# Third layer of a four-layer graph network: adding the gathered source rows to the expansion on VectorE instead of by TensorE's identity product

## The chip, the cores and the metric

The kernel runs on one core of a Trainium2 chip. A core has TensorE (PE), VectorE (DVE), ScalarE (ACT), GpSimd (POOL) and SyncE (SP), each with a queue of its own, which it works through in order; they meet in semaphores. The metric is device microseconds (us) of one execution, the median of several.

## The reference

A graph with 3125 nodes of 256 features and 53125 edges, sorted by destination, goes through four layers with a residual sum around each. The one that matters here is the last (numbered 3 from 0, the reference's `_L3_gnn_ref`), an attention with 8 heads of 32 features:

```python
x_l = (x @ W_l + b_l).reshape(n, H, C)
x_r = (x @ W_r + b_r).reshape(n, H, C)
x_j = x_l[src]
g = jax.nn.leaky_relu(x_r[dst] + x_j, NEG_SLOPE)
alpha = jnp.einsum('ehc,hc->eh', g, att) + jnp.log(edge_attr)[:, None]
ex = jnp.exp(alpha - segment_max(alpha, dst)[dst])
alpha = ex / (segment_sum(ex, dst)[dst] + 1e-16)
out = segment_sum(x_j * alpha[..., None], dst)
```

So each edge needs the row of its source plus the row of its destination, through a leaky rectifier, times `att`, summed over the 32 features of each head: its 8 scores.

## The kernel before

The edges are padded to 416 tiles of 128, one edge per partition. Layer 3's projections are written to DRAM (`XLD` holds x_l and, in 8 further columns, 0.2 times its product with `att`; `XRD` holds x_r). Then `stage_flash3` walks over the tiles in **pairs** (t, t+1), 16 tiles to a **chunk** of 8 pairs, and all engines follow one order that is written out by hand.

- **GpSimd** gathers `x_l[src]` for one tile at a time by indirect DMA (line 1803) into a ring `G` of 48 tiles. The first 48 are gathered in the stage before. A slot is refilled when TensorE has used it (semaphore `gathered`). After the last gather it adds the layer's bias to X (line 1807).
- **SyncE** loads, for each tile, the 128 rows of x_r from the first destination on (`XR`), and rows of indices that ScalarE turns into one-hot matrices `OT` and `OH`.
- **TensorE**, per pair: with `G` and the identity it writes the gathered rows of both tiles into a PSUM bank `Z` (line 2076), and adds the destination rows by two products of `OT` with `XR` (line 2081, the *expansion*, semaphore `summed`). There are three banks `Z`; a bank is free again when VectorE has read it (`bent`). Then, for the pair 32 tiles back, it sums the weighted rows by destination into a bank `SUM` (lines 2093 and 2095, `gathered`). In four of the eight pairs, at u = 1, 2, 4 and 6 (u counts the pairs of a chunk from 0), it first transposes an intermediate of the chunk's serial scan (lines 2053, 2056, 2057, 2060, and 2063 to 2066 at u = 6), and waits for VectorE to have it.
- **VectorE**, per pair, in this order: `keep` and `join` (lines 2002 and 2008, 3 columns each, the joins between neighbouring tiles of the sum), `weigh` (2015, rows of G times weights, in place, 30 tiles back), `score` (1924, the sum over each head's 32 features, one pair back), `bend` (1916, max(Z, 0) times att into `R`), and one piece of the serial scan over the chunk before (`chain`, lines 1932 to 1978) at u = 0 to 5. At u = 6 and 7 there is none.
- **ScalarE** builds the one-hot matrices, copies the sums from PSUM (line 1872) and takes the exponential once per chunk.

`bend`, its order and the expansion before:

```python
e.wait_ge(summed, t + 2)
e.scalar_tensor_tensor(R[...], Z[...], 0.0, bc_mid(att[:, :], 2), ALU.max, ALU.mult).then_inc(bent, 2)
...
keep(b); weigh(n); join(b); score(t - 2); keep(b + 1); bend(t); join(b + 1); chain(c, r)
```

Of the kernel before, what the change touches and what calls it, by code (L numbers as in the profile page):

```python
# [18 lines left out]
D = 256  # L19
NT = -(-NN // P)  # L20
NP = NT * P
ET = -(-NE // (32 * P)) * 32
# [23 lines left out]
ALU = mybir.AluOpType  # L46
# [1700 lines left out]
def stage_flash3(nc, env, A, G, acc):  # L1747
# [16 lines left out]
                                 "raised", "weighed", "w_flipped", "w_kept"))  # L1764
    bias_in, biased = sem("f3_bias"), sem("f3_biased")
    rescaled, scaled, gathered, added = sem("f3_rescaled"), sem("f3_scaled"), sem("f3_gathered"), sem("f3_added")
    cleared, copied = sem("f3_cleared"), sem("f3_copied")
    with ExitStack() as own:
        def sb(n, shape, dt=f32):
            return own.enter_context(nc.sbuf_tensor("f3_" + n, shape, dt))  # L1770
# [24 lines left out]
        with nc.Block() as block:  # L1795
# [115 lines left out]
            def _(e):  # L1911
                link = Link(e, linked)

                def bend(t):
                    e.wait_ge(summed, t + 2)
                    e.scalar_tensor_tensor(R[:, t // 2 % 2, :, :], Z[t // 2 % 3][:, :].rearrange("p (i f) -> p i f", i=2),  # L1916
                                           0.0, bc_mid(att[:, :], 2), ALU.max, ALU.mult).then_inc(bent, 2)

                def score(t):
                    e.wait_ge(bent, t + 2)  # L1920
                    c, i = t // CH, t % CH
                    if i == 0 and c >= 2:
                        e.wait_ge(sc_rows, c - 1)
                    e.tensor_reduce(S[:, c % 2, :].rearrange("p (h t) -> p t h", t=CH)[:, i:i + 2, :],
                                    R[:, t // 2 % 2, :, :].rearrange("p i (h f) -> p i h f", h=8), AX.X, ALU.add)\
                        .then_inc(scored, 2)
# [91 lines left out]
                for t in range(0, ET + LAG + 4, 2):  # L2018
                    b, n, c, u = t - LAG - 2, t - LAG + 2, t // CH - 1, t % CH // 2
                    if 0 <= b < ET:  # L2020
                        if b % QUAD == 0:
                            _, places = nc.values_load_multi_w_load_instructions(
                                g.base_d[0:1, b:b + QUAD], engines=[mybir.EngineType.DVE],
                                min_val=0, max_val=NP - 1,
                                skip_runtime_bounds_check_because="a window starts at the node of one of its edges")
                        keep(b)
                    if 0 <= n < ET:
                        weigh(n)
                    if 0 <= b < ET:
                        join(b)  # L2030
                    if 2 <= t <= ET:
                        score(t - 2)
                    if 0 <= b < ET:
                        keep(b + 1)
                    if t < ET:
                        bend(t)
                    if 0 <= b < ET:
                        join(b + 1)
                    if 0 <= c < NC:
                        for r in ((0,), (1, 2), (3,), (4,), (5,), (7,), (), ())[u]:  # L2040
                            chain(c, r)

            @block.tensor
            def _(e):
                e.wait_ge(consts, 1)
                for t in range(0, ET + LAG, 2):
                    a, c, u = t - LAG, t // CH - 1, t % CH // 2
                    if 0 <= c < NC:
                        if u == 1:
                            e.wait_ge(sc_kept, c + 1)  # L2050
                            if c >= 1:
                                e.wait_ge(w_kept, c)
                            e.transpose(ROWS[:, 0:P], S[:, c % 2, :], g.ident[:, :]).then_inc(sc_rows, 1)
                        if u == 2:
                            e.wait_ge(ahead_max, c + 1)
                            e.transpose(ROWS[0:1, P:2 * P], AF[:, 0, P - 1:P], g.ident[:, :])
                            e.transpose(ROWS[0:1, 2 * P:3 * P], AF[:, 1, P - 1:P], g.ident[:, :]).then_inc(tails, 1)
                        if u == 4:
                            e.wait_ge(crossed, c + 1)
                            e.transpose(ROWS[:, 3 * P:3 * P + 1], cin[:, :], g.ident[0:1, 0:1]).then_inc(brought, 1)  # L2060
                        if u == 6:
                            e.wait_ge(weighed, c + 1)
                            e.transpose(ROWS[:, P:2 * P], U[:, :], g.ident[:, :])
                            e.matmul(ROWS[:, 400:432], lhsT=by_head[:, :], rhs=AM[:, 0:32], start=True,
                                     stop=True)
                            e.matmul(ROWS[:, 432:448], lhsT=lanes[:, :], rhs=AM[:, 32:48], start=True,
                                     stop=True).then_inc(w_flipped, 1)
                    if t < ET:
                        q, z = t // QUAD, Z[t // 2 % 3]
                        if t % QUAD == 0:  # L2070
                            e.wait_ge(win_in[q % XQ], 64 * (q // XQ + 1))
                            if q >= RQ:
                                e.wait_ge(landed[q % RQ], 64 * (q // RQ))
                        if t >= 6:
                            e.wait_ge(bent, t - 4)
                        e.matmul(z[:, :], lhsT=g.ident[:, :], rhs=G[:, t % RING:t % RING + 2, 0:D], start=True,  # L2076
                                 stop=False)
                        if t % QUAD == 0:
                            e.wait_ge(turned, q + 1)
                        for n in (t, t + 1):  # L2080
                            m = e.matmul(z[:, n % 2 * D:(n % 2 + 1) * D], lhsT=OT[:, n % (2 * QUAD), :],  # L2081
                                         rhs=XR[:, n % (XQ * QUAD), :], start=False, stop=n % 2 == 1)
                        m.then_inc(summed, 2)
                    if 0 <= a < ET:
                        e.wait_ge(scaled, a + 2)
                        if a % QUAD == 0:
                            e.wait_ge(hot, a // QUAD + 1)
                        if a >= 4:
                            e.wait_ge(added, a - 2)
                        for n in (a, a + 1):  # L2090
                            bank = SUM[n % 4]
                            for h in range(2):
                                e.matmul(bank[:, h * P:(h + 1) * P], lhsT=G[:, n % RING, h * P:(h + 1) * P],  # L2093
                                         rhs=OH[:, n % HR, :], start=True, stop=True)
                            e.matmul(bank[0:8, 2 * P:3 * P], lhsT=W[:, n // CH % 2, n % CH:P:CH],  # L2095
                                     rhs=OH[:, n % HR, :], start=True, stop=True).then_inc(gathered, 1)
# [210 lines left out]
```

## Time and profile before

| | us |
|---|---|
| median of 3 runs | 3909.72 (3908.93 to 3911.19) |
| the profiled execution, its time | 3912.2 |
| its span | 3910.5 |
| PE busy in the span | 2269.1 (58%) |
| DVE busy | 2580.8 (66%) |
| ACT busy | 919.3 (24%) |
| POOL busy | 2210.6 (57%) |

The shares of the whole span are averages over many stages. The edge loop of layer 3 lies between 3070 and 3882 us of the span, and only its own rows say what holds it. In a timeline a row is one instruction, or several of one kind in a run (x4): start, duration, engine, line, output<-inputs, shapes, and in brackets how long the engine had been idle and what ended that. Instructions of VectorE overlap a little: the next can start before the last one's end. The ends of matmuls are modelled; their starts are better marks.

### The profile page before, as it was taken

How to read it: one execution, taken by the hardware profiler on the slowest of the kernel's cores; microseconds unless marked ns; L12 is line 12 of the kernel's file. 1: busy time of each engine (PE TensorE's matmuls, PEld its weight loads, DVE VectorE, ACT ScalarE, POOL GpSimd, SP SyncE). 2: the span in 40 equal slices, each digit the busy share in tenths (PEclk: the TensorE clock that was granted, in tenths of full speed). 3: DMA queues.
4: the chain of work that ended last, by engine and by line, in shares of the span. 5: the costliest groups of instructions: out<-in, count | busy, mean ns of one | idle time of the engine just before them, and what ended most of it. 6: DMA issues, size and time to landing. Idle time of an engine off the chain costs nothing. (4 is left out here: it accounts for less than half of the span.)

```text
span 3910.5 us, 53826 instructions
## 1 busy us (share of the span) xinstructions
PE 2269.1 (58%) x13884; PEld 1823.8 (47%) x13884; DVE 2580.8 (66%) x6818; ACT 919.3 (24%) x2370; POOL 2210.6 (57%) x2151
## 2 busy tenths in 40 slices
PE   5720666630016505732657656556565599999997
PEld 4510566530005403432656545555554366666664
DVE  2974888997549926677646465445445477777776
ACT  2100001000000000100646440000001366666663
POOL 0877677778137733053777736777742355555552
PEclk7555555765558755655778787777777799999998
DMA  3000333210112201053444425333323466666661
GB/s 126 6 7 21 100 100 95 63 30 3 49 32 63 52 20 40 7 169 101 104 106 106 106 56 179 105 105 105 105 70 109 149 185 185 185 185 185 185 180 35
DMA packets 298090, 372.68 MB, mean 95 GB/s; under 512 B 121189, under 2 KB 218061, under 8 KB 296397
## 3 DMA queue, kind: packets, MB, share of 16 engines
q0 software_dynamic: 87456, 170.60, 16.6%
q1 hardware_dynamic: 208088, 190.22, 16.5%
q10 hardware_dynamic: 2373, 9.93, 0.6%
q8 instruction: 63, 1.03, 0.1%
q14 instruction: 110, 0.90, 0.1%
HBM read 342.23 MB, written 33.44 MB: 96 GB/s over the span
## 5 line engine op out<-in xcount | busy, mean ns | idle before, releaser
L1546 DVE TENSOR_TENSOR acc<-acc,ps 128x256 f32 x832 | 351.0, 422 | 443.6 <-PE ps L1590 435.6
L1803 POOL DMA_INDIRECT G<-XLD,src_t_sb x368 | 369.1, 1003 | 369.7 <-PE ps L2095 285.7
L762 POOL DMA_INDIRECT RECD<-REC,rank_c x416 | 457.9, 1101 | 149.8 <-issue 126.6
L1453 POOL DMA_INDIRECT a_G<-H2D,src_t_sb x416 | 402.5, 967 | 187.3 <-issue 126.1
L1453 POOL DMA_INDIRECT a_G<-WHD,dsts_t x352 | 336.1, 955 | 162.8 <-issue 102.4
L1590 PE MATMUL ps<-a_OH,a_G 128*128 128x128 f32 x1664 | 302.2, 366 | 207.1 <-DMA a_G<-H2D,src_t_sb 200.4
L1590 PEld LDWEIGHTS ps<-a_OH,a_G 128*128 128x128 f32 x1664 | 292.9, 278 | 216.4 <-issue 207.8
L1590 PE MATMUL ps<-HT,a_G 128*128 128x128 f32 x1408 | 248.7, 356 | 162.1 <-ACT a_G L1490 157.7
L1590 PEld LDWEIGHTS ps<-HT,a_G 128*128 128x128 f32 x1408 | 238.1, 265 | 172.7 <-issue 160.1
L2093 PE MATMUL ps<-HT,G 128*128 128x128 f32 x1664 | 276.2, 289 | 0.1
L2076 PE MATMUL ps<-G,ident 128*128 128x512 f32 x416 | 230.8, 637 | 67.4 <-DVEq L1994 67.4
L860 PE MATMUL ps<-win_d,X 128*128 128x25 f32 x832 | 187.5, 389 | 139.0 <-DVE X L812 139.0
L2093 PEld LDWEIGHTS ps<-HT,G 128*128 128x128 f32 x1664 | 233.2, 191 | 57.1 <-issue 47.0
L1872 ACT ACTIVATE acc<-ps 128x381 f32 x416 | 199.6, 480 | 254.6 <-PE ps L2095 253.0
L1490 ACT ACTIVATE a_G<-a_G,a_W 128x128 f32<-128x128 f32 x704 | 210.0, 387 | 199.8 <-DMA a_G<-WHD,dsts_t 199.8
L860 PEld LDWEIGHTS ps<-win_d,X 128*128 128x128 f32 x832 | 181.3, 330 | 145.2 <-issue 102.7
L1916 DVE SCALAR_TENSOR_TENSOR f_R<-ps,f_att 128x512 f32<-128x512 f32 x208 | 143.7, 691 | 152.8 <-PE ps L2081 152.6
L409 POOL DMA_INDIRECT pre<-T,src_c_sb x144 | 164.6, 1143 | 114.3 <-POOLq L2169 67.8
L2081 PE MATMUL ps<-f_XR,HT 128*128 128x256 f32 x832 | 216.4, 383 | 0.0
L2081 PEld LDWEIGHTS ps<-f_XR,HT 128*128 128x128 f32 x832 | 160.2, 192 | 112.9 <-issue 101.7
L409 POOL DMA_INDIRECT X<-LTD,src_c_sb x176 | 167.6, 952 | 65.9 <-issue 56.1
L2095 PE MATMUL ps<-HT,f_W 128*8 128x128 f32 x832 | 162.8, 277 | 0.0
(438 smaller groups left out, 4907.3 us busy)
## 6 DMA issues: line engine op xcount, KB each, us to landing
f_XR<-XRD SPq DMA_DIRECT2D x416, 128.0 KB
f_rowb<-LRD SPq DMA_DIRECT2D x104, 256.0 KB, 3.5
sc_lka_picked<-in_src_row_dram SPq DMA_DIRECT2D x26, 512.0 KB
X<-in_src_row_dram SPq DMA_DIRECT2D x26, 512.0 KB
e_lk_row<-DLOW SPq DMA_DIRECT2D x52, 256.0 KB
sc_lka_row<-SLOW SPq DMA_DIRECT2D x34, 256.0 KB, 3.1
lk_row<-SLOW SPq DMA_DIRECT2D x30, 256.0 KB
RECD<-REC,rank_c POOLq DMA_INDIRECT x416, 2.2
```

The source lines that it names most:

```text
L409: e.indirect_dma_start(out=rows[:, at + c, :], out_offset=None, in_=table, in_offset=IOA(ap=part[:, c:c + 1], axis=0)).then_inc(self.lande ...
L762: e.indirect_dma_start(out=g.RECD[:, :], out_offset=IOA(ap=g.rank_c[:, j:j + 1], axis=0), in_=REC[:, j, :], in_offset=None).then_inc(lande ...
L860: m = e.matmul(g.ps[s][:, i * NT:(i + 1) * NT], lhsT=oht[:, s, i, :], rhs=base[:, s, i, :], start=True, stop=True)
L1453: e.indirect_dma_start(out=G[:, s, i, :], out_offset=None, in_=table, in_offset=IOA(ap=index[:, t:t + 1], axis=0))\
L1490: ins = e.activation(v, v, ACT.Copy, scale=W[:, s, i, h:h + 1])
L1546: e.tensor_tensor(w, w, g.ps[i % BANKS][:, 0:D].rearrange("p (h n) -> p h n", h=2), ALU.add).then_inc(added, 1)
L1590: m = e.matmul(g.ps[i % BANKS][:, h * P:(h + 1) * P], lhsT=rows[:, i, h * P:(h + 1) * P], rhs=OH[:, s, i, :], start=True, stop=True)
L1803: e.indirect_dma_start(out=G[:, t % RING, :], out_offset=None, in_=g.XLD[:, :], in_offset=IOA(ap=g.src_t[:, t:t + 1], axis=0))\
L1872: e.activation(acc[:, :, bass.ds(places[n % QUAD] + 1, P - 1)], SUM[n % 4][:, 0:3 * P].rearrange("p (k f) -> p k f", k=3)[:, :, 1:P], ACT. ...
L2076: e.matmul(z[:, :], lhsT=g.ident[:, :], rhs=G[:, t % RING:t % RING + 2, 0:D], start=True, stop=False)
L2081: m = e.matmul(z[:, n % 2 * D:(n % 2 + 1) * D], lhsT=OT[:, n % (2 * QUAD), :], rhs=XR[:, n % (XQ * QUAD), :], start=False, stop=n % 2 == 1)
L2093: e.matmul(bank[:, h * P:(h + 1) * P], lhsT=G[:, n % RING, h * P:(h + 1) * P], rhs=OH[:, n % HR, :], start=True, stop=True)
```

## The change

TensorE no longer writes the gathered rows into `Z`: the product with the identity goes, and the two products of the expansion each start their own half of the bank. VectorE's `bend` now adds the gathered rows of both tiles, from `G`, to the bank and writes the sum to `R`. A new instruction, `press`, does what `bend` did, from `R` to `R`. It is placed after the second `join` and waits for `bent`; `score` waits for it by a new semaphore, `pressed`. The wait for the landing of the gathered rows (`landed`) moves from TensorE to VectorE.

```diff
 def bend(t):
+    q = t // QUAD
+    if t % QUAD == 0 and q >= RQ:
+        e.wait_ge(landed[q % RQ], 64 * (q // RQ))
     e.wait_ge(summed, t + 2)
-    e.scalar_tensor_tensor(R[:, t // 2 % 2, :, :], Z[t // 2 % 3][:, :].rearrange("p (i f) -> p i f", i=2),
-                           0.0, bc_mid(att[:, :], 2), ALU.max, ALU.mult).then_inc(bent, 2)
+    e.tensor_tensor(R[:, t // 2 % 2, :, :], Z[t // 2 % 3][:, :].rearrange("p (i f) -> p i f", i=2),
+                    G[:, t % RING:t % RING + 2, 0:D], ALU.add).then_inc(bent, 2)
+
+def press(t):
+    e.wait_ge(bent, t + 2)
+    e.scalar_tensor_tensor(R[:, t // 2 % 2, :, :], R[:, t // 2 % 2, :, :], 0.0, bc_mid(att[:, :], 2),
+                           ALU.max, ALU.mult).then_inc(pressed, 2)
 def score(t):
-    e.wait_ge(bent, t + 2)
+    e.wait_ge(pressed, t + 2)
...
     if 0 <= b < ET:
         join(b + 1)
+    if t < ET:
+        press(t)
...
     if t % QUAD == 0:
         e.wait_ge(win_in[q % XQ], 64 * (q // XQ + 1))
-        if q >= RQ:
-            e.wait_ge(landed[q % RQ], 64 * (q // RQ))
     if t >= 6:
         e.wait_ge(bent, t - 4)
-    e.matmul(z[:, :], lhsT=g.ident[:, :], rhs=G[:, t % RING:t % RING + 2, 0:D], start=True,
-             stop=False)
...
-                     rhs=XR[:, n % (XQ * QUAD), :], start=False, stop=n % 2 == 1)
+                     rhs=XR[:, n % (XQ * QUAD), :], start=True, stop=True)
```

VectorE around the seventh pair of a chunk (u = 6), before, from the end of the sixth pair's piece of the scan (`f_AM`) to the load of the places for the next pair (ISA and TENSOR_LOAD rows set registers):

```order
L1978 TENSOR_SCALAR f_AM<-f_mask,f_DE 128x48
L2002 ISA
L2002 TENSOR_TENSOR f_kept<-acc,f_AL 128x3
L2015 TENSOR_TENSOR G<-G,f_W 128x2x256
L2008 TENSOR_TENSOR acc<-f_kept,ps 128x3
L1924 TENSOR_REDUCE f_S<-f_R 128x2x8
L2002 ISA
L2002 TENSOR_TENSOR f_kept<-acc,f_AL 128x3
L1916 SCALAR_TENSOR_TENSOR f_R<-ps,f_att 128x512
L2008 TENSOR_TENSOR acc<-f_kept,ps 128x3
L2022 TENSOR_LOAD base_d
```

And now, where every line after 1916 has moved by a few numbers:

```order
L1986 TENSOR_SCALAR f_AM<-f_mask,f_DE 128x48
L2010 ISA
L2010 TENSOR_TENSOR f_kept<-acc,f_AL 128x3
L2023 TENSOR_TENSOR G<-G,f_W 128x2x256
L2016 TENSOR_TENSOR acc<-f_kept,ps 128x3
L1932 TENSOR_REDUCE f_S<-f_R 128x2x8
L2010 ISA
L2010 TENSOR_TENSOR f_kept<-acc,f_AL 128x3
L1919 TENSOR_TENSOR f_R<-ps,G 128x512
L2016 TENSOR_TENSOR acc<-f_kept,ps 128x3
L1924 SCALAR_TENSOR_TENSOR f_R<-f_R,f_att 128x512
L2030 TENSOR_LOAD base_d
```

The reader of the bank is now the addition of line 1919, with G in place of att; `press` (line 1924) stands behind the second `join`; nothing else has moved.

TensorE at the same place, from the transpose of `f_U` to the sums of the pair 32 tiles back, before:

```order
L2063 MATMUL ps<-ident,f_U 128x128
L2064 MATMUL ps<-f_AM,f_by_head 128x32
L2066 MATMUL ps<-f_AM,f_lanes 128x16
L2076 MATMUL ps<-G,ident 128x512
L2081 MATMUL ps<-f_XR,HT 128x256 x2
L2093 MATMUL ps<-HT,G 128x128 x2
L2095 MATMUL ps<-HT,f_W 8x128
```

And now:

```order
L2073 MATMUL ps<-ident,f_U 128x128
L2074 MATMUL ps<-f_AM,f_by_head 128x32
L2076 MATMUL ps<-f_AM,f_lanes 128x16
L2087 MATMUL ps<-f_XR,HT 128x256 x2
L2099 MATMUL ps<-HT,G 128x128 x2
L2101 MATMUL ps<-HT,f_W 8x128
```

The product of G with the identity is gone; the expansion (now line 2087) follows the transposes directly.

## Rows read from the trace of the kernel before

**Rows 1.** Stretches: busy us (x instructions) of PE, PEld, DVE, ACT, POOL; clock; DMA.

```profile
3200.00:3300.00 100.00, 100.00 (x511) 66.64 (x510) 73.38 (x248) 66.42 (x157) 54.29 (x54) 1.00 0.66 188
```

**Rows 2.** Groups by line, VectorE, 3200 to 3700 us: shapes, count; busy, mean; idle before.

```profile
L1916 DVE SCALAR_TENSOR_TENSOR f_R<-ps,f_att 128x512 f32<-128x512 f32 x133 | 91.9, 691 | 94.6 <-PE ps L2081 94.6
```

**Rows 3.** Who waited for whom, VectorE, 3200 to 3700 us: total us, times, longest.

```profile
DVE f_R L1916 <- PE ps L2081: 94.6, 115, 1.6
```

**Rows 4.** Timeline, VectorE: start, duration, line, operation, operands [idle before <-releaser].

```profile
3303.50 0.15 DVE L2002 TENSOR_TENSOR f_kept<-acc,f_AL 128x3 f32<-128x3 f32 x1
3303.57 0.69 DVE L1916 SCALAR_TENSOR_TENSOR f_R<-ps,f_att 128x512 f32<-128x512 f32 x1
3304.17 0.15 DVE L2008 TENSOR_TENSOR acc<-f_kept,ps 128x3 f32 x1
3304.23 0.40 DVE L1961 TENSOR_TENSOR_SCAN f_cin<-f_whole,f_tail 1x128 f32<-1x128 f32 x1
3304.67 0.15 DVE L1964 TENSOR_TENSOR f_last<-f_cin,f_ends 1x8 f32<-1x8 f32 x1
...
3334.25 0.40 DVE L1961 TENSOR_TENSOR_SCAN f_cin<-f_whole,f_tail 1x128 f32<-1x128 f32 x1
```

**Rows 5.** Timeline, TensorE, a chunk's seventh pair.

```profile
3312.32 0.33 PE L2063 MATMUL ps<-ident,f_U 128*128 128x128 f32 x1
...
3312.86 1.10 PE L2076 MATMUL ps<-G,ident 128*128 128x512 f32 x2
3313.80 1.03 PE L2081 MATMUL ps<-f_XR,HT 128*128 128x256 f32 x4
```

**Rows 6.** One line's instructions: duration in ns, min/median/max; first and last start.

```profile
L2015 DVE TENSOR_TENSOR G<-G,f_W x208: 677/691/694, 3109.3 to 3877.8; 128x512 f32<-128x512 f32 x104
...
L1803 POOL DMA_INDIRECT G<-XLD,src_t_sb x368: 940/946/1447, 3117.7 to 3805.2; - x184
```

**Rows 7.** Timeline, VectorE, from the end of the sixth pair.

```profile
3311.65 0.24 DVE L1978 TENSOR_SCALAR f_AM<-f_mask,f_DE 128x48 f32<-128x48 f32 x1
...
3313.14 0.15 DVE L2002 TENSOR_TENSOR f_kept<-acc,f_AL 128x3 f32<-128x3 f32 x1
3314.94 0.69 DVE L1916 SCALAR_TENSOR_TENSOR f_R<-ps,f_att 128x512 f32<-128x512 f32 x1 [1.64 <-PE ps L2081]
3315.55 0.15 DVE L2008 TENSOR_TENSOR acc<-f_kept,ps 128x3 f32 x1
3315.90 0.17 DVE L2002 TENSOR_TENSOR f_kept<-acc,f_AL 128x3 f32<-128x3 f32 x1 [0.20 <-DVE acc L2008]
```

**Rows 8.** Timeline, VectorE, the loop's first pairs.

```profile
3074.09 0.69 DVE L1916 SCALAR_TENSOR_TENSOR f_R<-ps,f_att 128x512 f32<-128x512 f32 x1 [4.03 <-PE ps L2081]
3074.88 0.69 DVE L1924 TENSOR_REDUCE f_S<-f_R 128x16 f32<-128x512 f32 x1
...
3087.08 0.69 DVE L1916 SCALAR_TENSOR_TENSOR f_R<-ps,f_att 128x512 f32<-128x512 f32 x1 [0.24 <-PE ps L2081]
...
3088.80 0.69 DVE L1916 SCALAR_TENSOR_TENSOR f_R<-ps,f_att 128x512 f32<-128x512 f32 x1 [0.24 <-PE ps L2081]
...
3098.69 0.40 DVE L1961 TENSOR_TENSOR_SCAN f_cin<-f_whole,f_tail 1x128 f32<-1x128 f32 x1
```

**Rows 9.** Timeline, TensorE, after idle time at the loop's start and in its tail.

```profile
3099.15 0.22 PE L2060 MATMUL ps<-ident,f_cin 1*128 1x1 f32 x1 [1.91 <-DVE f_cin L1961]
...
3861.88 0.33 PE L2063 MATMUL ps<-ident,f_U 128*128 128x128 f32 x1 [1.47 <-DVE f_AM L1978]
```

**Rows 10.** Stretches, as in rows 1, after each of those.

```profile
3099.70:3103.00 3.30, 3.30 (x7) 2.00 (x6) 0.71 (x2) 0.85 (x1) 0.00 (x0) 0.50 0.59 169
3850.00:3865.00 15.00, 12.01 (x79) 7.97 (x79) 10.72 (x50) 10.80 (x30) 0.00 (x0) 1.00 0.01 2
```

**Rows 11.** Timeline, VectorE and GpSimd, near the loop's end.

```profile
3806.42 13.98 DVE L2002 TENSOR_TENSOR f_kept<-acc,f_AL 128x3 f32<-128x3 f32 x1
...
3806.68 13.69 POOL L1807 TENSOR_TENSOR X<-X,f_bias 128x6400 f32<-128x6400 f32 x1
```

More of the change, by code:

```diff
@@ L1766, in stage_flash3 @@
     rescaled, scaled, gathered, added = sem("f3_rescaled"), sem("f3_scaled"), sem("f3_gathered"), sem("f3_added")
-    cleared, copied = sem("f3_cleared"), sem("f3_copied")
+    cleared, copied, pressed = sem("f3_cleared"), sem("f3_copied"), sem("f3_pressed")
     with ExitStack() as own:
```

## The prediction

> **What bounds the kernel now.** First read the busy time of the engines in stretches of the last layer's edge loop. In a typical 100 us of it TensorE is busy for 100.00 us at full clock (1.00, the 2.4 GHz level) and VectorE for 73.38 us [rows 1]. TensorE sets the pace; the reader is to see that nothing else is near it.
>
> Second, the groups of VectorE and its waits over 500 us of the loop [rows 2, 3]: its 133 fused instructions (line 1916, the first reader of the products) have 94.6 us of idle time before them, all of it waiting for the expansion matmuls of line 2081, in 115 waits. So VectorE's spare time is about 19%, and that is what the change spends.
>
> Third, the period. The scan of line 1961 comes once per chunk of 16 tiles (8 pairs): at 3304.23 and at 3334.25 us, **30.02 us per chunk** [rows 4]. The loop has 24 such chunks from the pair where both halves of TensorE's step run to the last expansion (tiles 32 to 415).
>
> **What TensorE loses.** The identity product of a pair starts at 3312.86 and the expansion at 3313.80 [rows 5]: 0.94 us per pair, 7.5 us per chunk. TensorE's own work falls from 30.0 to 22.5 us per chunk. It then no longer sets the pace unless VectorE stays under that.
>
> **What VectorE gains.** First its own time now. 500 us less 94.6 us of waits leaves 405.4. A waiting instruction also lets the one before it run out: the small copy of line 2002 lasts 0.15 us, but is followed after 0.07 us where nothing waits (3303.50, 3303.57) [rows 4], so each of the 115 waits hides 0.08 us more, 9.2 us. 396.2 us over 500/30.02 = 16.66 chunks is **23.8 us per chunk**.
>
> The old fused instruction becomes an addition of the same size (one operand in PSUM, 512 values per lane) at the same 0.69 us: in rows, every 512-wide instruction of VectorE lies at 0.69, whether it reads PSUM [rows 4] or only SBUF (0.691 median, line 2015) [rows 6]. New is one more instruction per pair, `press`, 512 wide, from SBUF: 0.69 us long, 0.60 us from its start to the next start, as the fused one is now followed by line 2008 (3303.57, 3304.17) [rows 4]. But it needs the addition's result, so the overlap with that is lost. A dependent successor starts 0.04 us after its predecessor's end (3304.23 + 0.40, then 3304.67) [rows 4]. So `press` starts 0.69 + 0.04 = 0.73 us after the addition and its successor at 1.33 us, where the successor now stands at 0.66 (3303.57 to 3304.23): +0.67 us. Six pairs of a chunk are followed by a piece of the chunk's serial scan and pay this. Two are followed by the next pair's small copy, which today waits for the end of line 2008: it starts 0.96 us after the fused instruction (3314.94, 3315.90) [rows 7], so these pay only 1.33 - 0.96 = 0.37. Together 6 x 0.67 + 2 x 0.37 = 4.8, VectorE's chunk becomes **28.6 us**.
>
> Bounds of that: below, `press` could cost 0.60 in every pair if its wait were free (0.5 us per chunk less); above, the same wait on the same semaphore is seen once exposed, in the loop's first pair: the fused instruction at 3074.09 lasts 0.69 and its reduction starts at 3074.88, 0.10 us after the end [rows 8], which gives 0.06 x 8 = 0.5 us more. I take 0.04, since its successor has two operands as `press` has, while the reduction is of another kind, and keep 28.1 and 29.1 as bounds.
>
> **A wait that takes the removed one's place.** At four of the eight pairs TensorE transposes something of the serial scan before it expands the pair's tiles, so there the expansion can't run ahead. At the seventh pair: VectorE finishes line 1978 at 3311.65 + 0.24 = 3311.89 [rows 7]. TensorE can start 0.06 us after a VectorE end (3098.69 + 0.40, then 3099.15) [rows 8, 9], needs 0.54 us for line 2063 and its two followers and 1.03 us for the expansion [rows 5], and VectorE starts 0.11 us after that (3313.80 + 1.03, 3314.94) [rows 5, 7]: 1.74 us. VectorE gets there by its own work at 3313.14 + 0.07 = 3313.21, 1.32 us. Wait: 0.4 us per chunk. By the same working the other three points are within some 0.1 us of no wait; I add 0.1. VectorE's chunk: 29.1 us, with the bounds 28.6 and 29.6.
>
> **The clock.** TensorE will now idle 29.1 - 22.5 = 6.6 us per chunk, and only where it waits for VectorE, at the four points: 1.6 us each on average, the longer ones near 2. The trace shows both outcomes. After idling 1.91 us (before 3099.15) [rows 9] its granted clock went to 0.50, the 1.2 GHz level, and stayed there from 3099.7 to 3103.0 [rows 10]. In the loop's tail it idled up to 1.47 us [rows 9] and was busy for 12.01 of 15 us, and the clock stayed at 1.00 [rows 10]. A stretch of 3.3 us at half clock loses half of its work, 1.7 us. At the fifth pair TensorE has that much in hand; at the seventh, where VectorE already waits, it is paid. I let one chunk in four pay: 0.4 us. **Forecast per chunk: 29.5 us**, against 30.0: -0.5 x 24 = -12.5 us.
>
> **Ends of the loop.** In the first 8 pairs nothing stands between addition, `press` and reduction. Now a pair takes 1.72 us there, set by TensorE (3087.08, 3088.80) [rows 8]; then VectorE sets it, 0.60 + 0.79 + 0.73 = 2.1 us: 8 x 0.4 = +3.2. Of the 4.03 us wait for the first products [rows 8] about half (identity and expansion are equally wide) goes: -1.9. In the next 8 pairs `press` adds 8 x 0.67, and the four points give back 4 x 0.94: +1.6. Together +3 us.
>
> The waits for the gathered rows move from TensorE to VectorE. Where they stand now TensorE has no idle time at all [rows 1], and VectorE reaches them later than TensorE does: 0. Near the loop's end GpSimd's bias addition (13.69 us) holds a small VectorE copy for 13.98 us [rows 11]; that stays, whichever instruction it meets.
>
> **Sum.** 3912.2 us of the profiled execution - 12.5 + 3 = 3902.7. The median of the three runs lies 2.5 us below that execution, so **3900 us**.
>
> **Rivals.** *No change.* The exposed wait costs its upper bound, 29.6, and the low clock is paid in up to a third of the chunks, 0.6: 29.7 to 30.2 us. Time: 24 x -0.3 + 3 to 24 x 0.2 + 3, 3905 to 3917. For it: gain and unknowns are of one size. *Slower.* TensorE's clock falls at the seventh pair of nearly every chunk, because the new idle times there are longer than the 1.91 us that lost it. Price 1.7 us per chunk: 29.1 to 29.6 + 1.7 = 30.8 to 31.3, +19 to +31 and +3 at the ends: 3931 to 3943. It decides from 30.2 us per chunk on (24 x 0.2 + 3 = 7.8). Against it: after a low stretch at the fifth pair TensorE comes to the seventh without idle time, so not both can be lost. *The port.* `press` reads two operands from SBUF while GpSimd issues gathers; the fused instruction read one. If such an instruction had to wait out a running gather, it would wait 0.54 (GpSimd's share) [rows 1] x half of 0.946 us [rows 6] = 0.26 us per pair, 192 x 0.26 = +50 us: 3950. The Trainium skill (SBUF — State Buffer, "Who interferes with whom") says that a VectorE instruction with two SBUF inputs contends with a GpSimd instruction that reads SBUF, and that the loser blocks fully. By that rule the sum would be this rival's; the 13.98 us copy [rows 11] agrees with it. Against it for gathers: line 2015, two SBUF operands too, took 677 to 694 ns in all 208 cases beside them [rows 6].
>
> **How the numbers follow.** About 0.2%, 7.8 us, is what a measurement here tells from no change. Forecast (chunks of 28.6 to 29.6 us, 3879 to 3902): 0.53. No change: 0.25. Slower by the clock, from the deciding 3918 to 3943: 0.18. The port: 0.04. So faster 0.53, same 0.25, slower 0.22. The range 3880 to 3928 leaves out the port, the upper half of the clock's case, and a little at the lower end, where `press` would be free and the clock never fall.
>
> **What would show it.** Right: chunk period near 29.5 us; VectorE over 90% busy in the loop, its wait for line 2081's successor down from 5.7 to about 1 us per chunk, most of it at the seventh pair; TensorE at 75 to 80%, with a clock between 0.9 and 1.0. Wrong: `press` starting later than 0.73 us after the addition; long waits of VectorE in every chunk with a clock well under 0.9; instructions of `press` far over 0.69 us.

## The result, and the profile after

The changed kernel takes **3935.35 us** (median of 4 runs, 3933.04 to 3936.35); the kernel before took 3910.45 us beside it. The ratio is 1.0063, 95% interval 1.0046 to 1.0081: slower by 18 to 32 us, where the prediction said about 10 us faster. It lies outside the predicted range, on the side of the rival *slower by the clock*.

First the stretches of the loop after, to be set beside [rows 1]. Columns as there: busy us and instructions of PE, PEld, DVE, ACT, POOL, then the granted clock.

```profile
3200.00:3300.00 100.00, 82.40 (x437) 59.41 (x438) 86.83 (x265) 64.31 (x154) 52.26 (x52) 0.91 0.61 177
3200.00:3700.00 500.00, 413.87 (x2232) 296.46 (x2233) 442.37 (x1351) 324.63 (x769) 270.77 (x261) 0.93 0.63 180
3318.60:3321.60 3.00, 3.00 (x13) 1.91 (x11) 2.89 (x10) 0.49 (x1) 1.74 (x2) 0.50 0.65 162
3356.00:3359.00 3.00, 3.00 (x12) 2.14 (x10) 2.12 (x6) 1.05 (x5) 1.25 (x2) 0.50 0.66 203
```

TensorE is no longer the bound: 413.87 of 500 us busy (83%), where it was 100%. VectorE is at 442.37 (88%). But neither is full, and TensorE's clock is no longer 1.00: it is 0.93 over the 500 us, and the last two rows are stretches of 3 us in which it stood at 0.50, the 1.2 GHz level.

The same groups and waits of VectorE as in [rows 2, 3], 3200 to 3700 us:

```profile
L1924 DVE SCALAR_TENSOR_TENSOR f_R<-f_R,f_att 128x512 f32<-128x512 f32 x131 | 91.4, 697 | 4.8
L1919 DVE TENSOR_TENSOR f_R<-ps,G 128x512 f32<-128x512 f32 x130 | 89.2, 686 | 25.7 <-PE ps L2087 25.2
```

```profile
DVE f_R L1919 <- PE ps L2087: 25.2, 31, 1.6
DVE f_kept L2010 <- DVE f_AF L1946: 9.5, 16, 0.6
DVE f_kept L2010 <- ACT acc L1872: 7.1, 12, 0.6
```

The wait for the expansion fell from 94.6 to 25.2 us, so the exchange took place as forecast; the 131 instructions of `press` cost 91.4 us of busy time. What is left of the waiting, 25.2 us in 500/30.65 = 16.3 chunks, is 1.5 us per chunk. Forecast were 0.5 us of plain waiting and 0.4 us for the clock. The two other rows are waits of `keep` of 0.6 us, two per chunk counted over all such rows, behind pieces of the scan; they come back below.

Now two chunks that follow each other, in VectorE's timeline. The scan of line 1969 (line 1961 before) marks their ends:

```profile
3315.46 0.68 DVE L1919 TENSOR_TENSOR f_R<-ps,G 128x512 f32<-128x512 f32 x1
3316.07 0.15 DVE L2016 TENSOR_TENSOR acc<-f_kept,ps 128x3 f32 x1
3316.25 0.69 DVE L1924 SCALAR_TENSOR_TENSOR f_R<-f_R,f_att 128x512 f32<-128x512 f32 x1
3316.86 0.41 DVE L1969 TENSOR_TENSOR_SCAN f_cin<-f_whole,f_tail 1x128 f32<-1x128 f32 x1
...
3326.95 0.69 DVE L1919 TENSOR_TENSOR f_R<-ps,G 128x512 f32<-128x512 f32 x1 [0.43 <-PE ps L2087]
...
3346.33 0.41 DVE L1969 TENSOR_TENSOR_SCAN f_cin<-f_whole,f_tail 1x128 f32<-1x128 f32 x1
...
3356.83 0.69 DVE L1919 TENSOR_TENSOR f_R<-ps,G 128x512 f32<-128x512 f32 x1 [0.84 <-PE ps L2087]
...
3360.72 0.69 DVE L1919 TENSOR_TENSOR f_R<-ps,G 128x512 f32<-128x512 f32 x1 [0.96 <-PE ps L2087]
...
3377.41 0.41 DVE L1969 TENSOR_TENSOR_SCAN f_cin<-f_whole,f_tail 1x128 f32<-1x128 f32 x1
```

The first chunk takes 3346.33 - 3316.86 = 29.47 us, the second 31.08. The mean of the 22 chunks from 3132.89 to 3807.18 us is 30.65 us; before it was 30.05, of which [rows 4] show one. The first rows also show the order and the price of the new pair of instructions: addition at 3315.46, `join` at 3316.07, `press` only at 3316.25, 0.11 us after the addition's end (3315.46 + 0.68).

And TensorE in the same two chunks, at the transposes of u = 4 (line 2070) and u = 6 (line 2073):

```profile
3317.32 0.22 PE L2070 MATMUL ps<-ident,f_cin 1*128 1x1 f32 x1 [2.09 <-DVE f_cin L1969]
3317.47 1.39 PE L2087 MATMUL ps<-f_XR,HT 128*128 128x256 f32 x4
...
3325.17 0.33 PE L2073 MATMUL ps<-ident,f_U 128*128 128x128 f32 x1 [0.55 <-DVE f_AM L1986]
...
3346.79 0.22 PE L2070 MATMUL ps<-ident,f_cin 1*128 1x1 f32 x1 [2.10 <-DVE f_cin L1969]
3346.94 1.13 PE L2087 MATMUL ps<-f_XR,HT 128*128 128x256 f32 x4
...
3354.65 0.33 PE L2073 MATMUL ps<-ident,f_U 128*128 128x128 f32 x1 [2.06 <-DVE f_AM L1986]
...
3355.18 1.52 PE L2087 MATMUL ps<-f_XR,HT 128*128 128x256 f32 x4
```

In the first chunk TensorE idles 2.09 us before u = 4; the clock falls (the expansion lasts 1.39 us in place of 1.13, and the stretch from 3318.60 stands at 0.50). It then needs longer for its work up to u = 6, and arrives there with 0.55 us of idle time left: VectorE waits 0.43 us at 3326.95 and nowhere else. In the second chunk the clock stays up after the 2.10 us at u = 4, so TensorE is early at u = 6, idles 2.06 us there, and the clock falls *then*. The products of u = 6 and u = 7 run at half clock, and VectorE waits 0.84 and 0.96 us for them. Nothing covers those. Why the clock fell after 2.09 us in one chunk and held after 2.10 us in the next, no row here shows.

Of the 22 chunks, 12 are of the second kind (2.05 to 2.35 us idle at u = 6; 30.98 to 31.40 us). In the other 10 TensorE idles 0.55 to 0.71 us there; 4 of them take 29.47 to 29.83 us, and in 6 the clock falls again at u = 2, where the idle time is 1.59 to 1.71 us (as in the other 16 chunks, where it holds), and VectorE waits 0.7 to 1.1 us more (30.09 to 30.60 us).

The rest of the profile is as before. In the list of one line's instructions (ns, min/median/max), `press` and `weigh`, beside the gathers as in [rows 6]:

```profile
L1924 DVE SCALAR_TENSOR_TENSOR f_R<-f_R,f_att x208: 691/693/769, 3072.8 to 3866.8; 128x512 f32<-128x512 f32 x104
```

```profile
L2023 DVE TENSOR_TENSOR G<-G,f_W x208: 676/691/721, 3115.5 to 3900.3; 128x512 f32<-128x512 f32 x104
```

The stall by GpSimd's bias addition [rows 11] is there too, 13.96 us.

### The profile page after: what moved, and what is told of

The parts are those of the page before. It is cut to its first block and busy times, and to the rows that moved or that the text cites. A ratio compares the mean times of both kernels' runs of the same rounds, so it can differ in the third digit from the quotient of the medians.

```text
span 3932.8 us, 53411 instructions
## 1 busy us (share of the span) xinstructions
PE 2145.0 (55%) x13468; PEld 1773.6 (45%) x13468; DVE 2711.5 (69%) x7026; ACT 919.7 (23%) x2370; POOL 2229.1 (57%) x2151
## 3 DMA queue, kind: packets, MB, share of 16 engines
q1 hardware_dynamic: 208088, 190.22, 16.3%
## 5 line engine op out<-in xcount | busy, mean ns | idle before, releaser
L1803 POOL DMA_INDIRECT G<-XLD,src_t_sb x368 | 385.5, 1047 | 375.9 <-PE ps L2101 291.8
L2099 PE MATMUL ps<-HT,G 128*128 128x128 f32 x1664 | 298.3, 306 | 0.0
L2087 PE MATMUL ps<-f_XR,HT 128*128 128x256 f32 x832 | 255.2, 436 | 70.4 <-DVEq L2002 67.2
L2099 PEld LDWEIGHTS ps<-HT,G 128*128 128x128 f32 x1664 | 253.8, 206 | 66.1 <-issue 52.8
L1919 DVE TENSOR_TENSOR f_R<-ps,G 128x512 f32<-128x512 f32 x208 | 142.7, 686 | 45.4 <-PE ps L2087 44.7
L2101 PE MATMUL ps<-HT,f_W 128*8 128x128 f32 x832 | 171.2, 290 | 0.0
L1924 DVE SCALAR_TENSOR_TENSOR f_R<-f_R,f_att 128x512 f32<-128x512 f32 x208 | 144.8, 696 | 9.2 <-DVE f_R L1919 0.5
```

The lines of the kernel that those rows point to most:

```text
L1803: e.indirect_dma_start(out=G[:, t % RING, :], out_offset=None, in_=g.XLD[:, :], in_offset=IOA(ap=g.src_t[:, t:t + 1], axis=0))\
```

## The experiments

All kernels are the changed one with small edits; each was timed in rounds with the kernel before on the same chip, and ratios are to that. Two theories stood at the start: (A) TensorE's clock, lost in idle time that the change creates, is what turned a gain into a loss; (B) VectorE's own added work is simply larger than costed. "Chunk" is the mean distance between the scans that write `f_cin`, over the 22 chunks from the second such scan on. The kernels of the experiments have some added lines: there the addition is line 1931, `press` 1938, the old one-pass `bend`, where it is used, 1924, and `keep` 2027; the expansion is 2113 or 2115, and the transposes of u = 4 and u = 6 are 2093 and 2096. In them VectorE's wait for the landed rows stands in every pair, not in every second one.

### Give TensorE useless work where it idled

`FILL` gives, per u, a number of 128-column products of the identity with a matrix of ones. They go to the pair's own bank, which the expansion then overwrites; nothing reads them.

```diff
 # TensorE, ahead of the transposes of the chunk's scan
+if LAG <= t < ET and u in FILL:            # FILL = {2: 6, 4: 6, 6: 6}
+    e.wait_ge(bent, t - 4)
+    for _ in range(FILL[u]):
+        e.matmul(Z[t // 2 % 3][:, 0:P], lhsT=g.ident[:, :], rhs=g.ones[:, :], start=True, stop=True)
```

> The changed kernel, and in each steady chunk six 128-column products of the identity with ones, written to the bank that the pair's expansion then overwrites, in front of TensorE's waits at the pairs u = 2, 4 and 6: some 1.3 us of work that nobody needs, in idle times of 1.6 to 2.1 us. Theory (TensorE's clock falls in those idle times, and the low stretches cost VectorE its extra waits): the granted clock of the loop goes from 0.91-0.95 to 1.00, VectorE's waits per chunk fall from 1.45 us to about 0.6, the chunk goes from 30.65 to 29.7 us, the time to about 3913 us. Rival (the clock costs nothing, the chunk is VectorE's own work and its waits for the transposes): clock up or not, the chunk stays at 30.6 us or grows, since the extra products delay the transposes: 3935 us or more.

Measured: 3910.89 us, ratio 0.9992 (0.9983 to 1.0002), chunk 29.54 us. Its stretch of 500 us, its idle times before u = 4 and u = 6, and VectorE's wait:

```profile
3200.00:3700.00 500.00, 475.34 (x2936) 359.19 (x2935) 458.32 (x1407) 337.43 (x798) 286.26 (x271) 1.00 0.67 188
```

```profile
3347.11 0.22 PE L2093 MATMUL ps<-ident,f_cin 1*128 1x1 f32 x1 [0.56 <-DVE f_cin L1986]
...
3354.96 0.33 PE L2096 MATMUL ps<-ident,f_U 128*128 128x128 f32 x1 [0.52 <-DVE f_AM L2003]
```

```profile
DVE f_R L1931 <- PE ps L2115: 7.2, 17, 0.4
```

TensorE does work that nobody uses, and the kernel is faster than without it by the difference of the two ratios, 0.71% of 3912 = 28 us (24.5 by the medians, taken beside different runs of before). The clock stands at 1.00, VectorE's wait is 7.2 us in 17 waits, 0.42 us per chunk, all at u = 6: the wait that the prediction worked out there as 0.4. **Theory A is shown**: the low clock costs 30.65 - 29.54 = 1.1 us per chunk. The changed kernel agrees: its shortest chunk, whose low stretch is covered, takes 29.47 us. Theory B has a part: with the clock up, the chunk is 29.54 where the forecast had 29.1.

### Which of the idle times matters

```diff
-FILL = {2: 6, 4: 6, 6: 6}
+FILL = {4: 6}        # the first run
+FILL = {6: 6}        # the second run
```

> The changed kernel with six small identity products ahead of the transposes of the chunk's pair u=4 alone (they compute nothing that is used). Clock theory with the place that matters: the idle time at u=4 shrinks to about 0.6 us, but the one at u=6 stays at 2.1 us in every chunk, the clock falls there, and the seventh and eighth pair of nearly every chunk run low, where VectorE has nothing to cover it: 30.6 to 31.1 us per chunk, 3930 to 3946 us, no better than the changed kernel or worse. Rival (each stretch of idle time costs alike, wherever it is): one of two such idle times is gone, so about half of what all three fills together gave back (24.6 us) comes back: about 3923 us, 30.1 us per chunk.

> The changed kernel with six small identity products ahead of the transposes of the chunk's pair u=6 alone. Clock theory with the place that matters: the clock still falls at u=4 in some chunks (mean granted clock of the steady part below 1.00), but PE makes that up before u=6 out of idle time it has there, so the chunk takes 29.5 to 29.9 us and the time is 3911 to 3920 us, nearly all of what the three fills gave back. Rival (each stretch of idle time costs alike): about 3923 us, 30.1 us per chunk.

Measured, products at u = 4 alone: 3963.65 us, ratio 1.0125 (1.0108 to 1.0141), chunk 31.97 us, **worse than without any**. The 500 us, TensorE at one u = 6, and VectorE's wait:

```profile
3200.00:3700.00 500.00, 432.83 (x2343) 317.15 (x2342) 426.54 (x1303) 312.79 (x740) 259.57 (x251) 0.91 0.62 174
```

```profile
3337.19 0.39 PE L2096 MATMUL ps<-ident,f_U 128*128 128x128 f32 x1 [2.06 <-DVE f_AM L2003]
```

```profile
DVE f_R L1931 <- PE ps L2115: 42.7, 37, 1.8
```

With u = 4 filled, TensorE comes early to u = 6 in every one of the 22 chunks (1.93 to 2.35 us idle) and loses the clock there; in 8 of them it stays low on through u = 7 and falls at u = 2 as well, and those take 33.4 to 33.7 us. That is more than the 30.6 to 31.1 us that the theory gave, since the expectation had counted only one loss per chunk. The rival's 3923 us is far off.

Products at u = 6 alone: 3924.84 us, ratio 1.0029 (1.0017 to 1.0041), chunk 30.18 us.

```profile
3200.00:3700.00 500.00, 433.51 (x2483) 318.69 (x2482) 448.53 (x1375) 332.65 (x786) 285.52 (x265) 0.96 0.66 184
```

```profile
DVE f_R L1931 <- PE ps L2115: 17.9, 26, 1.3
```

Here the theory as put down failed. It said that a loss at u = 4 is made up before u = 6 and costs next to nothing; the 19 chunks in which TensorE idles 2.1 us at u = 4 take 30.2 to 30.6 us (in 3 of them the clock falls at u = 2 instead) and only the three with 1.15 to 1.24 us there take 29.5 to 29.6. With the products added at u = 6 TensorE has no idle time left to make up the loss (0 in most chunks), so VectorE waits 17.9 us in 500, 1.1 us per chunk. So a low stretch is free only as far as TensorE has idle time behind it, and the useless products eat that too. The time is the rival's, 3923 us, but not its reason: filling u = 4 alone lost 0.6%, filling u = 6 alone won 0.3%, so the places are not alike.

### The start of the loop

The addition on VectorE only from tile 32 on; before that, the identity product as in the kernel before.

```diff
+def ADDS(t):
+    return t >= 32
 def bend(t):
+    if not ADDS(t):
+        e.wait_ge(summed, t + 2)
+        e.scalar_tensor_tensor(R[...], Z[...], 0.0, bc_mid(att[:, :], 2), ALU.max, ALU.mult).then_inc(bent, 2)
+        return
...
+        if not ADDS(t):
+            e.matmul(z[:, :], lhsT=g.ident[:, :], rhs=G[:, t % RING:t % RING + 2, 0:D], start=True, stop=False)
```

> The changed kernel, but for the tiles 0 to 31, the loop's start, the identity product stays on TensorE and VectorE has no addition and no press. Theory (the start, where addition, press and reduction wait for each other and TensorE is mostly idle, costs 8 us of the 25): the first scan of the second chunk comes again at about 3124 to 3126 us of the span instead of 3132.9, the time is about 3927 us, and the steady chunks stay at 30.6 us. Rival (the start costs little, the 8.8 us come from the first pairs of the steady part): 3933 to 3935 us.

Measured: 3930.63 us, ratio 1.0040 (1.0026 to 1.0054). The loop's second scan comes at 3130.55 us, not at 3124 to 3126, but the loop itself began later in this execution, so that scan is to be set against the end of the set-up (the last instruction that fills `f_by_head`). VectorE's timeline of the kernel before, of the changed one, and of this run:

```profile
3069.76 0.29 DVE L1992 TENSOR_TENSOR f_by_head<-f_lanes 128x128 f32<-128x128 f32 x1
...
3124.11 0.40 DVE L1961 TENSOR_TENSOR_SCAN f_cin<-f_whole,f_tail 1x128 f32<-1x128 f32 x1
```

```profile
3069.41 0.29 DVE L2000 TENSOR_TENSOR f_by_head<-f_lanes 128x128 f32<-128x128 f32 x1
...
3132.89 0.41 DVE L1969 TENSOR_TENSOR_SCAN f_cin<-f_whole,f_tail 1x128 f32<-1x128 f32 x1
```

```profile
3075.30 0.29 DVE L2017 TENSOR_TENSOR f_by_head<-f_lanes 128x128 f32<-128x128 f32 x1
...
3130.55 0.41 DVE L1986 TENSOR_TENSOR_SCAN f_cin<-f_whole,f_tail 1x128 f32<-1x128 f32 x1
```

54.35 us before, 63.48 with the change, 55.25 here: the start costs 9.1 us, of which this gives back 8.2. By the ratios the whole time falls by 0.0023 x 3912 = 9 us, with about 0 to 18 us where both intervals are taken together; the steady chunks lose the clock as before (30.91 us on average in the profiled execution, the slowest of five).

### `press` behind the chain piece

```diff
     if 0 <= b < ET:
         join(b + 1)
-    if t < ET:
+    if t < ET and not LATE:
         press(t)
...
     chain(c, r)
+    if t < ET and LATE:      # LATE = True
+        press(t)
```

> The changed kernel with press moved behind the chunk's scan piece. The same instructions. Theory (the exposed wait of press, 0.10 us after the addition's end, and the scan pieces that press holds up, 0.6 us each in front of TensorE's transposes, are on VectorE's path): in six pairs the wait is hidden, 0.12 us each, and press covers the time until the expansion at u = 2 and 6 is there: VectorE's own work about 28.4 us per chunk, waits down from 1.45 to about 0.5, chunk 28.8 to 29.2 us, time about 3895 us. Rival (the clock alone sets the extra time): the low stretches stay, the chunk falls by the 0.7 us of hidden waits at most, 29.9 us, 3918 us.

Measured: 3850.15 us, ratio 0.9839 (0.9822 to 0.9855): 1.6% faster than before, much more than expected. Chunk 27.23 us on average, in two kinds: 26.56 to 26.73, and 28.07 to 28.25.

```profile
3200.00:3700.00 500.00, 441.64 (x2507) 319.32 (x2507) 479.35 (x1524) 364.92 (x862) 301.00 (x295) 0.97 0.72 204
```

```profile
DVE f_R L1931 <- PE ps L2113: 10.2, 16, 1.0
```

```profile
3316.86 0.41 DVE L1986 TENSOR_TENSOR_SCAN f_cin<-f_whole,f_tail 1x128 f32<-1x128 f32 x1
3317.30 0.15 DVE L1989 TENSOR_TENSOR f_last<-f_cin,f_ends 1x8 f32<-1x8 f32 x1
3317.49 0.16 DVE L1990 TENSOR_TENSOR f_tail<-f_last,f_ends 1x8 f32<-1x8 f32 x1
3317.74 0.69 DVE L1938 SCALAR_TENSOR_TENSOR f_R<-f_R,f_att 128x512 f32<-128x512 f32 x1
3318.35 0.15 DVE L2027 TENSOR_TENSOR f_kept<-acc,f_AL 128x3 f32<-128x3 f32 x1
```

Three things go at once. `press` no longer waits out the addition: in the changed kernel it starts 0.18 us after `join` (3316.07, 3316.25), where a next instruction can start after 0.07 [rows 4]. In the six pairs with a piece of the scan that is 0.11 x 6 = 0.7 us per chunk; at u = 6 and u = 7, which have none, `press` still stands right behind `join` and starts 0.18 us after it. The plain wait at u = 6 (0.42 us) is gone: the piece of the scan for which TensorE waits there is now finished one `press` earlier. And the two waits of `keep` behind pieces of the scan, 1.2 us per chunk in the changed kernel (9.5, 7.1 and, behind line 1964, 2.4 us of 500) and as much in the kernel before (10.4 and 8.9 us, the two rows below), vanish: the only row left is that of TensorE.

```profile
DVE f_kept L2002 <- DVE f_whole L1956: 10.4, 17, 0.9
DVE f_kept L2002 <- DVE f_AF L1938: 8.9, 15, 0.6
```

`press` needs nothing of the piece ahead of it and stands where VectorE would have stood still; `keep` follows it after 0.61 us (3317.74, 3318.35). The releasers named in these rows had ended by then. The trace of the kernel before has a register load in VectorE's queue right ahead of `keep` in every second pair, the load of the places (TENSOR_LOAD, line 2022, 0.34 us). In 3200 to 3700 us all 34 waits of `keep` of 0.5 us or more hold such a load: it starts 0.04 us after the end of the piece, and `keep` 0.21 us after the load (0.56 in one case). With `press` late the loads run while `press` or another instruction is at work, and no such wait is left. No run moved the load alone, so this is read from the traces, not shown by an experiment.

Together 2.3 of the 29.54 - 26.57 = 3.0 us by which the chunks with full clock differ; the remaining 0.7 us is not put down to anything here. What remains besides is the clock, 0.97: in 9 of the 22 chunks it falls at u = 6, after 1.38 to 1.55 us of idle time, and these are the longer ones.

### Only where TensorE has idle time

The addition on VectorE only in the four transposing pairs, the identity product in the other four; `press` behind `join`.

```diff
 def ADDS(t):
-    return t >= 32
+    return t >= 32 and t % F3_CHUNK // 2 in (1, 2, 4, 6)
```

> The change made only in the pairs u = 1, 2, 4 and 6 of a chunk, from tile 32 on; the other pairs, and all of the first 32 tiles, keep the identity product. Theory (each moved pair takes 0.94 us from TensorE and gives VectorE 0.44 to 0.74): TensorE's own work 30.0 - 3.8 = 26.2 us per chunk, VectorE's 23.8 + 2.7 = 26.5, chunk about 27 us with the waits of both, time about 3840 us, and TensorE hardly idle, clock 1.00. Rival (with both engines near their limit each waits for the other at the four transposes): chunk 28.5 to 29 us, 3875 to 3885 us.

Measured: 3885.75 us, ratio 0.9926 (0.9910 to 0.9943), chunk 28.92 us: the chunk is in the range of the expectation's rival, and the time is just above it.

```profile
3200.00:3700.00 500.00, 462.84 (x2511) 319.16 (x2509) 425.19 (x1365) 343.31 (x813) 285.21 (x278) 1.00 0.68 192
```

```profile
DVE f_R L1924 <- PE ps L2113: 31.3, 35, 1.2
```

The clock is at 1.00 and neither engine is full: VectorE waits 31.3 us (1.8 us per chunk) at the pairs with the identity product. Work that adds up over a chunk need not add up pair by pair.

### Both at once

`press` late, identity product in the first 32 tiles and at u = 3 and u = 7; and `press` late, identity product in the first 32 tiles, few useless products.

```diff
 LATE = True
+ADDS(t): t >= 32 and t % F3_CHUNK // 2 not in (3, 7)     # the first run
+ADDS(t): t >= 32;  FILL = {4: 3, 6: 4}                   # the second run
```

> VectorE's second pass behind the chain piece in every pair, the identity product kept on PE in the first 32 tiles and in the pairs u=3 and u=7 of every chunk, the addition on VectorE in the other six. If both engines' work adds up: VectorE 26.57 us per chunk less two second passes of 0.60 plus about 0.45 us of waiting for PE in each of the two pairs, 26.2 to 26.4 us; PE 22.5 + 2 x 0.94 = 24.4 us and idle for less than in the run with the second pass late alone, so the clock stays at 1.00: some 3820 to 3830 us with the old start of the loop. Rival: the two identity pairs stand right behind the transposes' pairs and make VectorE wait more there than they save; then 27 us per chunk, 3842 to 3850 us.

> VectorE's second pass behind the chain piece, the addition on VectorE from the 32nd tile on, and three and four small identity products ahead of the transposes at u=4 and u=6. Clock theory: what separates the run with the second pass late alone (27.23 us per chunk on average) from its best chunks (26.57 us) is the clock alone; with it kept up every chunk takes 26.5 to 26.6 us, granted clock 1.00, and with 8 us back at the start of the loop the time is 3825 to 3832 us. Rival: the longer chunks of that run have another cause; then 27.2 us per chunk and about 3842 us.

Measured: with the two identity pairs 3841.03 us, ratio 0.9814 (0.9798 to 0.9831), chunk 26.97 us, the rival's case: the clock is at 1.00, but VectorE waits at the identity pair of u = 7 and the addition behind it.

```profile
DVE f_R L1924 <- PE ps L2115: 10.6, 18, 0.7
DVE f_R L1931 <- PE ps L2115: 5.6, 17, 0.3
```

With the products: 3829.26 us, ratio 0.9785 (0.9769 to 0.9802), chunk 26.61 us, as theory A had it.

```profile
3200.00:3700.00 500.00, 476.18 (x2840) 351.11 (x2840) 489.06 (x1561) 373.95 (x885) 310.80 (x301) 1.00 0.74 208
```

VectorE is busy for 489 of 500 us and waits for TensorE nowhere in them. The second kind of chunk (28.1 us) of the run with `press` late alone is gone, which shows that the clock made it.

### The best version

The identity product at u = 3 alone, without and with useless products at u = 6.

```diff
 LATE = True
+ADDS(t): t >= 32 and t % F3_CHUNK // 2 != 3
+FILL = {}            # the first run
+FILL = {6: 4}        # the second run
```

> Second pass behind the chain piece; from the 32nd tile on the addition on VectorE in seven pairs of a chunk and the identity product on PE in the pair u=3 alone, where the run with two identity pairs showed no waiting before the one-pass form. No useless products. VectorE's work: 26.57 less one second pass of 0.60 us, 25.97 us per chunk. Theory that the clock goes by PE's idle time: the product of 0.94 us stands ahead of the transposes of u=4 and fills the idle time there (0.3 us left), but at u=6 1.4 us stay; if the clock holds: 26.0 to 26.1 us per chunk, 3812 to 3818 us. Rival: 1.4 us at u=6 are enough to lose the clock, as in half of the chunks of the run with the second pass late alone, and a low stretch costs 1.5 us: 26.7 to 27.5 us per chunk, 3830 to 3850 us.

> The same with four small identity products ahead of the transposes of u=6 (nothing uses them). Theory: PE is left with no idle time over 0.7 us in a chunk, granted clock 1.00, 25.95 to 26.05 us per chunk whatever the other run does, 3811 to 3817 us. Rival: with VectorE's work at 25.97 us PE (22.5 + 0.94 + about 1.0 of products + its waits for VectorE) becomes late somewhere and VectorE waits 0.3 to 0.6 us for it, as at u=7 in the run with two identity pairs: 26.3 to 26.6 us, 3820 to 3828 us.

Measured: 3822.60 us, ratio 0.9768 (0.9751 to 0.9784), chunk 26.28 us without; 3824.19 us, 0.9773 (0.9757 to 0.9790), chunk 26.21 us with. The two can't be told apart, nor, by their intervals, from the run with `press` late and few useless products. The rows are those of the run without:

```profile
3200.00:3700.00 500.00, 461.88 (x2644) 330.20 (x2643) 485.67 (x1559) 378.26 (x895) 323.80 (x304) 1.00 0.74 211
```

```profile
3333.48 0.22 PE L2093 MATMUL ps<-ident,f_cin 1*128 1x1 f32 x1 [0.31 <-DVE f_cin L1986]
...
3340.15 0.33 PE L2096 MATMUL ps<-ident,f_U 128*128 128x128 f32 x1 [0.88 <-DVE f_AM L2003]
```

The identity product now does useful work in the idle time before u = 4 (0.31 us left), and after the 0.9 us that are left at u = 6 the clock stays up. In two of the 22 chunks TensorE idled 1.28 us at u = 6: in one the clock fell, and that chunk took 27.99 us; in the other it held, and that one took 26.44, the others 26.06 to 26.44. In the second run the first of them takes 26.41 us, and the clock falls in no chunk. VectorE waits for TensorE nowhere in it, so the rival's wait did not come, though the time lies in the rival's range, 3820 to 3828 us. Both times are a little above the expected 3811 to 3818 us: the chunk came out 0.2 us longer than the sum had it, 24 x 0.2 = 5 us. The version without useless work is 2.3% faster than the kernel before.

## Why the prediction was wrong

The forecast was 29.5 us per chunk, -12.5 us in the loop and +3 us at its start. Measured: 30.65 against 30.05 us, +0.6 x 24 = +14 us, and +9.1 us at the start. Step by step:

- **What TensorE loses**: right in the main. It is idle for 17% of the stretch, where 20 to 25% was forecast. A clock of 0.93 means half clock in 14% of the 500 us, by estimate 35 us more of busy time; without them it would be busy for 76%. In the run with useless products the exchange is to be seen without the clock.
- **VectorE's own work**: the sum gave 28.6 us with bounds 28.1 and 29.1. Measured with the clock up: 29.54 - 0.42 of waiting = 29.1, the upper bound. The term that was mis-sized is the exposed wait of `press`: taken as 0.04 us from the small dependent instruction of the scan, measured as 0.10 to 0.11 us, the value of the row at 3074.88 [rows 8] that was kept as the bound. The better row was the one with the same semaphore behind an instruction of the same width. The sign named for this came: `press` starts 0.78 to 0.80 us after the addition, not 0.73. Price: 0.4 us per chunk (29.54 against 29.1), about 10 us. (The lower bound as worked out, 0.60 in every pair, is 8 x 0.60 = 4.8, the sum itself; 0.07 less in each pair gives the 0.5. Nothing hung on it.)
- **The wait at u = 6**: right, 0.43 against 0.4 us.
- **The clock**: the mechanism was put down, with the two places that matter most and the right price of one loss (the 12 chunks take some 31.1 us, 1.6 more than the shortest; forecast 1.7), but its frequency was wrong. "Let one chunk in four pay" had no row behind it. The rows had only two cases, 1.91 us that lost the clock and 1.47 that kept it [rows 9, 10], and the idle times worked out for the change (1.6 us on average, the longer ones near 2) lay between them and above. The argument against frequent losses, that a loss at u = 4 leaves no idle time at u = 6, is right in the main (0.55 us are left at 3325.17); but it only says that not both are lost, not that neither is. In each of the 22 chunks exactly one of the two was lost, 10 times that at u = 4 and 12 times that at u = 6, and the second is the one that is paid in full. Forecast 0.4, measured 1.1 us per chunk, some 17 us. **This is the step that failed**: the low clock paid in one chunk of four, where it was paid in full in 12 of 22, and 6 others paid 0.6 to 1.1 us for a loss at u = 2, a place that the step did not name.
- **The start of the loop**: +3 forecast, +9.1 measured. In the first eight pairs VectorE takes 2.19 us per pair as forecast (2.1); in the next eight the step gave back 4 x 0.94 = 3.8 us of VectorE's waits for TensorE, but those are 7.0 us where they were 7.7 before. TensorE's clock fits that: 0.67 from 3070 to 3100 us where it was 0.90 before, and 0.50 from 3103.2 to 3116.8 where it was 1.00. The step had counted TensorE's savings and no clock. No run changed the clock there alone: the one that kept the identity product got 8.2 us back with all of the change undone at the start.
- **The port**: that rival fell. `press` took 691 to 769 ns in all 208 cases, `weigh` 676 to 721, with gathers issued all through the loop. Of the 208, 142 overlap the issue of a gather and only 13 lasted over 700 ns; in all 13 a gather began within 0.05 us of the start of `press`. That is under 1 us in the whole loop, where the rival had 50. The Trainium skill (SBUF — State Buffer, "Who interferes with whom") has VectorE and GpSimd exclude each other where a VectorE instruction uses the shared port. For gathers issued by GpSimd no run here shows such a block; for its arithmetic on SBUF the 13.96 us stall agrees.

Put together: 10 + 17 + 6 = 33 us, of the 35 us between 3900 and 3935. The rival *slower by the clock* named the mechanism and, with 3931 to 3943 us, the time, but not the way there: the clock fell at u = 6 in 12 of 22 chunks, not in nearly all, with smaller losses in 6 others, 30.65 us where the rival had 30.8 to 31.3, and the start of the loop added what was missing.

The Trainium skill (TensorE: Matmul & The Clock Gate, "A second HAM failure mode: psum-queue depth-cycling") tells of a kernel in which short idle times between groups of matmuls make the clock swing between its two levels. The traces here agree, 0.91 to 0.95 per 100 us with falls in every chunk.

## What to carry to other kernels

Work taken off TensorE in a loop that it bounds becomes idle time in a few places, not evenly spread; where the trace shows the clock lost after idle times of that size, count the loss in every round of the loop, at the place where nothing covers it, instead of guessing how often it comes. Leave TensorE a piece of the work that fits into an idle time: with `press` late, the identity product at u = 3 alone kept the clock up in all but one of 22 chunks, as useless products had done, and took work off VectorE besides. And put a new dependent instruction not behind its producer but where its engine stands still anyway: that was worth 2.9 us per chunk here (29.54 to 26.61, both with the clock up), 70 us, over five times the gain of 12.5 us that was forecast for the loop. That is the larger part of the way from 0.6% slower to 2.3% faster.

## What was not expected of the hardware

- Useless matmuls made the kernel faster by 28 us, and useless matmuls in one of two places made it slower by 0.6%, since they moved the loss of the clock to the place where it is paid.
- The idle times of 1.93 to 2.35 us ahead of u = 6 were followed by the low clock in every chunk that had them (12 with the change, 22 with products at u = 4 alone), 1.38 to 1.55 us in the run with `press` late was so in 9 of 22 chunks, and 1.28 us in the run with the identity product at u = 3 in one of two; after about 0.9 us the clock was not seen to fall in the steady chunks of any run. The same idle time did not always lose it: of 16 chunks of the changed kernel with 2.07 to 2.10 us ahead of u = 4 it did so in 10, and after the 1.59 to 1.71 us ahead of u = 2 in 6 of 22. What decides that is open.
- VectorE's small copy `keep` stands still for 0.6 us behind certain pieces of the scan, in the kernel before too. With an instruction of 0.69 us between them that has nothing to do with either, the wait is gone. In the traces a register load of 0.34 us stands in each of these waits; it was not tried by itself.
